# First x piece ahead of the patches, a six-deep ring for x, and earlier candidate statistics in an eight-core attention and deformable convolution kernel

## What was changed

The first piece of x is issued right behind `proj`, and the two patch loads follow it, ahead of the second piece. Units 0 and 1 run ahead of layer 0, so 30 units stand before or among the layers and two behind. The ring has six buffers. The candidates' statistics stand in VectorE's stream ahead of units 30 and 31 rather than behind unit 31. Waits are moved to match: the first matmul of `ps_y2` for the first patch (L408) waits for the statistics of units 0 and 1, and unit 2 now waits for the first patch's statistics, as unit 0 did. The count of matmuls, statistics and bytes is unchanged.

```diff
-        RING = 4
+        RING = 6
...
+        FIRST_UNITS = 2
         PLAN = {"project": 1, "half": 2, "logits": 2, "mix": 1, "update": 1}
...
         def schedule(unit, parts):
 
             u = 0
+            while u < FIRST_UNITS:
+                unit(u)
+                u += 1
             for l in range(LAYERS):
...
             parts("candidates", LAYERS)
             while u < UNITS:
+                if u == UNITS - 2:
+                    parts("statistics", LAYERS)
                 unit(u)
                 u += 1
...
                 sp.dma_start(proj[:, :, :], a["proj"]).then_inc(proj_loaded, 16)
-                sp.dma_start(patch, a["patches"][:, 0, :]).then_inc(patch_loaded, 16)
-                sp.dma_start(others[:, :, :], a["patches"][:, 1:, :]).then_inc(patch_loaded, 16)
                 for s in range(STEPS):
+                    if s == 1:
+                        sp.dma_start(patch, a["patches"][:, 0, :]).then_inc(patch_loaded, 16)
+                        sp.dma_start(others[:, :, :], a["patches"][:, 1:, :]).then_inc(patch_loaded, 16)
                     if s >= RING:
...
                     if u == 0:
+                        pe.wait_ge(w_in_loaded, 16)
+                        pe.wait_ge(blank, BLANK)
+                    elif u == FIRST_UNITS:
 
                         pe.wait_ge(cand_step, 1)
...
                             pe.wait_ge(weights_loaded, 16)
-                            pe.wait_ge(w_in_loaded, 16)
...
-                            pe.wait_ge(blank, BLANK)
+                            pe.wait_ge(y2_summed, FIRST_UNITS)
...
+                    elif name == "statistics":
+
+                        dve.wait_ge(cand_made, 1)
+                        for h in range(2):
+                            done = nc.vector.bn_stats(candstat[:, h, :], ps_k[:, h, :])
+                        link(done, cand_step, 3)
+                        link(nc.vector.bn_aggr(cand[:, 0, :], candstat[:, :, :]), cand_step, 4)
+                        link(nc.vector.tensor_tensor(cand[:, 0, 0:1], cand[:, 0, 0:1], ps_w, ALU.add), cand_step, 5)
 
                 schedule(unit, part)
-
-                dve.wait_ge(cand_made, 1)
-                for h in range(2):
-                    done = nc.vector.bn_stats(candstat[:, h, :], ps_k[:, h, :])
-                link(done, cand_step, 3)
-                link(nc.vector.bn_aggr(cand[:, 0, :], candstat[:, :, :]), cand_step, 4)
-                link(nc.vector.tensor_tensor(cand[:, 0, 0:1], cand[:, 0, 0:1], ps_w, ALU.add), cand_step, 5)
                 own_stats(STEPS - 1)
```

## The computation

```python
x = x of shape (4, 128, 128, 128)                    # float32, B C H W
# block 0: only the last 32x32 patch of each image is changed
y2 = conv1x1(x, Wf, bf); m2, v2 = y2.mean((2, 3)), y2.var((2, 3))      # over the whole image
for _ in range(4):
    stopped = stopped | ftest_decision(patch)         # F test of conv1x1(patch, Wf) against m2, v2
    patch = where(stopped, patch, attn(patch))        # Q, K, V by 1x1; softmax; 1x1; + patch
x = x.at[:, :, 96:, 96:].set(patch)
# block 1
xd = relu(group_norm(conv1x1(x, w1), g1, b1))         # 32 channels
out1 = deform_conv(xd, conv3x3(xd, w_off), w_def)
out = relu(group_norm(conv1x1(out1 + xd, w3), g3, b3)) + x
```

## The kernel as it stood

| | |
|---|---|
| time, median of 3 | 477.99 us (476.56 to 482.37) |
| profiled execution | 478.56 us, span of its slowest core (6) 476.8 us |
| spans of the cores | 459.2 to 476.8 us |
| mean granted clock, core 6 / the others | 0.792 / 0.815 to 0.855 |
| PE, DVE, ACT busy over the span | 79%, 49%, 41% |
| loads of x pieces | 16 x 1920 KB, median 13.0 us from issue to landing |
| load of `others` | 1536 KB, 12.3 us from issue to landing |
| `y2` matmuls, L356 | 256, 667 ns median, first start 26.3 us, last 135.9 us |

### Profiler output for the unedited kernel

How to read it: one execution, slowest core, us unless ns; L and a number is a source line. 1 busy time by engine, 2 the same in 40 slices (tenths; PEclk the granted TensorE clock), 3 DMA queues, 4 the chain that set the end, 5 groups by cost and what they waited for, 6 DMA issues and landing times. The chain is left out here.

```text
span 476.8 us, 18931 instructions; the slowest of 8 cores (459.2 to 476.8 us)
## 1 busy us (share of the span) xinstructions
PE 374.4 (79%) x8664; PEld 210.0 (44%) x8664; DVE 231.5 (49%) x502; ACT 197.8 (41%) x335; POOL 24.5 (5%) x34
## 2 busy tenths in 40 slices
PE   0876959999856175799999999999999995999200
PEld 0332334433322012464665755657565663677000
DVE  0224626474675234332275564756647563343272
ACT  1301302223204004442556675566657664555160
POOL 7000000000000200010000010100101000100000
PEclk9975877888875565555599998999999998589755
DMA  7997989597900335830013030120301007100037
GB/s 211 322 332 247 276 219 293 193 299 252 296 10 0 84 72 149 186 91 1 3 37 76 4 91 22 49 64 5 92 21 41 4 19 157 26 5 3 8 96 256
DMA packets 21477, 54.98 MB, mean 115 GB/s; under 512 B 5584, under 2 KB 8144, under 8 KB 20816
## 3 DMA queue, kind: packets, MB, share of 16 engines
q1 hardware_dynamic: 20960, 53.34, 38.9%
q10 hardware_dynamic: 432, 0.37, 0.3%
HBM read 40.78 MB, written 5.96 MB: 98 GB/s over the span
## 5 line engine op out<-in xcount | busy, mean ns | idle before, releaser
L906 PE MATMUL ps_taps<-hats,xt 32*32 32x252 f32 (+5 forms) x5760 | 144.1, 323 | 1.7 <-issue 1.6
L998 DVE SCALAR_TENSOR_TENSOR hats<-ps_py,hats 128x504 f32<-128x504 f32 (+1 forms) x160 | 90.7, 629 | 86.4 <-ACT hats L830 86.4
L906 PEld LDWEIGHTS ps_taps<-hats,xt 32*32 32x32 f32 x5760 | 114.9, 113 | 38.8 <-issue 34.4
L840 ACT ACTIVATE samples<-ps_taps 128x672 f32<-128x672 f32 (+1 forms) x80 | 54.7, 683 | 96.3 <-PE ps_taps L906 96.3
L823 ACT ACTIVATE dist<-ps_px,neg 128x504 f32<-128x504 f32 (+1 forms) x80 | 51.3, 642 | 36.0 <-PE ps_px L884 35.7
L830 ACT ACTIVATE hats<-dist,one 128x504 f32<-128x504 f32 (+1 forms) x80 | 49.7, 674 | 0.0
L884 PE MATMUL ps_px<-rows,selb 128*128 128x504 bf16 (+1 forms) x80 | 33.7, 421 | 12.7 <-issue 8.2
L356 PE MATMUL ps_y<-xr,w_in 128*32 128x480 f32 x256 | 41.1, 714 | 3.0 <-issue 1.6
L874 PE MATMUL ps_side<-shared,woffk 96*32 96x512 f32 x192 | 29.3, 755 | 12.5 <-DMA shared<-xd 12.5
L480 DVE BATCH_NORM_STATS2 y2stat<-ps_y 128x6 f32<-128x480 f32 x32 | 20.8, 657 | 20.6 <-PE ps_y L356 20.5
L375 PE MATMUL ps_k<-patch,proj 128*32 128x512 f32 x32 | 18.9, 724 | 14.1 <-DMA others<-in_patches 14.1
(11 more groups left out here) (192 smaller groups left out, 346.0 us busy)
## 6 DMA issues: line engine op xcount, KB each, us to landing
xr<-in_x SPq DMA_DIRECT2D x16, 1920.0 KB, 13.0
shared<-xd SPq DMA_DIRECT2D x96, 66.0 KB
out<-hh SPq DMA_DIRECT2D x16, 256.0 KB, 4.0
xres<-in_xown SPq DMA_DIRECT2D x2, 1280.0 KB, 12.5
offset_rows<-parts SPq DMA_DIRECT2D x32, 54.0 KB
rows<-offset_rows SPq DMA_DIRECT2D x8, 216.0 KB
others<-in_patches SPq DMA_DIRECT2D x1, 1536.0 KB, 12.3
shared<-in_xown SPq DMA_DIRECT2D x2, 768.0 KB, 8.6
```

What stands on the lines that cost most here:

```text
L840: nc.scalar.activation(samples[:, 2 * pair:2 * pair + 2, :, first:first + p], ps_s[:, 2 * pair:2 * pair + 2, 0:WROWS * K * p].rearrange("p ...
L906: mm = nc.tensor.matmul(ps_s[IC * j:IC * j + IC, g, lo * p:(hi + 1) * p], xt[own, row // WROWS % SLOTS, row % WROWS, t, part], taps[n][own ...
L998: nc.vector.scalar_tensor_tensor(hats[:, u % 2, m, own], ps_py[:, half, 0:n], 0.0, hats[:, u % 2, 0, own], towards, ALU.mult).then_inc(til ...
```

## Forecast, written ahead of the run

The prediction took TensorE and the load of x to bound the first phase in turns. About 9 us off the units' end, less 1.5 for attention-chain waits, plus 1.7 of tail, gave about 9 us: 469.0 us, range 462.0 to 477.0.

## Measured

The edit saved 1.2% of the run time.

The kernel after took 476.35 us in the median of its runs (471.14 to 483.39), the kernel before 480.18 us beside it (476.56 to 482.55). Some executions of either kernel are slower by some per cent at a lower granted clock, and the ratios here compare only the others, which for the kernel after took 471.14 to 471.62 us. The ratio is 0.9875 with a 95% interval of 0.9838 to 0.9913: about 6 us faster, within 2%. On another chip the same kernel gave 0.9941 (0.9885 to 0.9996), about 3 us. The profiled execution took 471.14 us; its slowest core, 7, has a span of 469.4 us.

The account below looks back on a forecast made before the run.

Parts of the forecast that it names:

- the 9 us of standstills that were to go: First phase, TensorE: later standstills, 14 - 5 = 9 us, vanish once TensorE alone sets the pace after layer 0.
- the sum: Whole kernel: 9 us off the units' end, less 1.5 for attention-chain waits, plus 1.7 of tail, about 9 us faster.
- the main term of the sum: First phase: later standstills of TensorE, put down to x, go; 14 - 5 = 9 us.
- A piece of x is missing where every engine stands still: At 36 to 38 and 64 to 68 us: engines wait for x; some 14 of TensorE's 17 us idle are for x.
- Six buffers recover about 9 us of lost transfer: At 40 to 60 and 80 to 100 us: ring of four loses 9 us of transfer; six buffers recover most.
- The patches land 6 us later, and the two units ahead fill 3.6 us of it: Phase start: patches land near 20, not 14.1 us; units 0 and 1 fill 3.6 us; layer 0 ends 4 us later.
- The candidates' statistics take 1.7 us out of the tail: Behind the units: the candidates' statistics, 139.20 - 137.46 = 1.7 us, leave VectorE's tail.
- The later standstills go, 9 us, and two units fewer stand at the end: After layer 0: TensorE alone sets the pace, 9 us of standstills go; two units fewer at the end save 3.6 us.

## Review

### Why the prediction was right in its time and wrong in its cause

The forecast was 469.0 us, about 9 us faster, with 462 to 477 as its range; the change made the kernel 1.25% faster (ratio 0.9875, 0.9838 to 0.9913), about 6 us, and 0.6% (0.9885 to 0.9996) when it ran once more on another chip. That the time fell into the range is luck: the 9 us of standstills that were to go did not go, and most of what was gained is not in the sum.

**The main cause.** The change moves the time so little because x was not what the first phase waited for. The last piece of x landed 11 us earlier (123.6 to 112.4 us, means of the cores), and TensorE ended the phase's matmuls on x (the units) 0.2 us earlier (131.17 to 130.93 us).

What it waited for was instructions. Inside the attention's logits, a row of 32x32 matmuls, it stood still for 12.7 us per core before and 12.8 us after, each time with "issue" as the releaser (the profile shows nothing that it waited for) and beside a transfer of 16384 bytes on the instruction queue. The standstills of over 0.7 us all end 2.2 to 3.0 us after such a transfer starts, and they stand at places of TensorE's stream that are whole multiples of 256 weight loads and matmuls apart, whatever work lies there; one of them (2.3 us per core) split the matmuls of one half piece of x before, and lies in the logits after.

With half of the logits' matmuls left out, four of 13 transfers went, the standstills in the logits fell from 12.7 to 2.5 us, and the units ended 16 us earlier (131.2 to 115.1 us), of which only 5.7 us are the removed matmuls' own time. With x loaded to a quarter from the fifth piece on and the instructions unchanged, the standstills of the second to fourth layer fell from 8.4 to 2.6 us per core. So they are refills of TensorE's instructions. That full DMA engines lengthen them is shown; that the refill's request waits behind packets of x is the reading that fits, as in these layers the transfer starts 0.5 to 1.4 us before TensorE stops with x thinned out, and with x in full as late as 2.8 us after it.

The Trainium skill, in "Runtime: NRT & Kernel Launch", section "Instruction fetch mechanics", says that an engine's instruction memory is refilled in blocks of 16 KiB, 256 instructions, by a DMA queue of its own, and that crossing a block is mostly hidden. The trace agrees on the block (16384 bytes, and 1024 matmul and weight-load records fewer for four transfers fewer); on "mostly hidden" it does not agree here, where a refill beside full DMA engines cost up to 5.2 us and TensorE stood still for over 0.7 us at 42 of the 104 refills of the eight cores.

**"A piece of x is missing where every engine stands still."** This step failed, and the main term of the sum with it. It was read from two facts, idle engines and full DMA engines, and not from what ended the wait. The waits of TensorE had no entry for x from the first patch matmul to the end of the phase's matmuls, in any core. The idle time was read rightly (about 17 us; 17.2 us on core 6), but none of it was for x, where 14 us were put down to it. In the kernel with half of the logits' matmuls, where TensorE does wait for x, the entry is there: "DMA xr<-in_x: 6.9, 4, 2.4". Pieces had landed 9 us and more ahead of their first matmul in the middle of the phase, and 3.2 us and more at the second and the last piece.

**"Six buffers recover about 9 us of lost transfer."** They did recover it: the DMA share between 40 and 60 us rose from 0.80 to 1.01, and the end of the load moved by 11 us. But the load's end was not the phase's. Six buffers alone gave a ratio of 0.994 (0.9891 to 0.9989), not the 0.98 that 9 us would be, and the logits still idled 13.1 us.

**"The patches land 6 us later, and the two units ahead fill 3.6 us of it."** The delay was right: the first patch matmul moved from 14.24 to 20.51 us, and 4.1 us of busy TensorE moved ahead of it. The end of layer 0 was forecast 4 us later and came 5.1 us later (the statistics that close it, 50.6 to 55.7 us). With 2.4 us less idle time outside the logits, 2.1 of it the split half piece above, this came out even. Undoing this part showed the same: six buffers and the earlier statistics without it gave 0.9929 (0.9878 to 0.9979), the whole change on the same chip 0.9941 (0.9885 to 0.9996). With four buffers it alone gave 1.0051 (0.9986 to 1.0116).

**"The candidates' statistics take 1.7 us out of the tail."** The direction was right; the tail became 1.1 us shorter (12.43 to 11.30 us). In the trace the last two units' statistics run behind the moved ones, which gives part of the 1.7 us back.

**"The later standstills go, 9 us, and two units fewer stand at the end."** The former is the term that failed: the standstills in the logits of the second to fourth layer fell from 8.4 to 6.6 us, those in the first layer's rose from 4.3 to 6.2 us. The two units at the end are the 4.1 us above, already spent on the delay.

**What stays open.** The tail's 1.1 us and the units' 0.2 us make 1.4 us of the 3 to 6 us measured (the first phase's factors were ready at 143.60 and 142.23 us). Even the 0.2 us are uncertain, as between executions TensorE's busy time in the phase moves by more than that with the granted clock. In the two profiled executions the rest of the program, whose code is the same, took 323.9 and 321.9 us, and in five other kernels' profiles 322.6 to 327.0 us. On the slowest core, which sets the time, 5.5 of 7.4 us of difference between those executions lay there. The runs don't tell whether the change has a part in that, so the source of most of the measured gain stays open.

### What to carry to other kernels

Before a standstill is put down to a load, look for the load in the waits: here "issue" between matmuls with no wait between them meant missing instructions, and a real wait for x was named as one. Counting the instructions ahead of each standstill shows it: the counts differ by multiples of 256. Compare when each piece landed with when it was first used; here pieces had landed at least 3 us ahead, and a ring of six alone gave 0.6% (0.1 to 1.1%) and no shorter standstills. Where a long row of tiny matmuls runs beside a heavy load, the number of instructions is the first thing to try to cut, and moving the load away from the row the second. Leaving out half of that row, and with it half of the sum, took 16 us off the phase here, while a load made gapless took off at most a few.

### What the runs showed of the hardware

- A refill of 16384 bytes for TensorE took 0.9 to 1.0 us as a transfer in most cases on core 6. A standstill of over 0.7 us for it ended 2.2 to 3.0 us after the transfer started, with much traffic or little. Of such standstills in the later layers' logits, those of the kernel before reached 5.2 us, at a DMA share of 0.95 to 1.0 in the longest. With x thinned to a quarter (DMA share 0.21 to 0.25 over 20 us) none was over 1.9 us.
- 13 refills fell into the phase in every core, before and after. The standstills for them lie multiples of 256 weight loads and matmuls apart, at the same places of the stream in every core. Most fell into the row of the shortest matmuls, but in six of the eight kernels one fell among the longer matmuls on x and stopped TensorE there too, for 1.5 to 5.0 us.
- Mean busy time of TensorE from the first patch matmul to the units' end varied from 94.4 to 99.2 us between kernels with the same instructions in that stretch (six buffers with and without the moved statistics), at a mean granted clock of 0.92 and 0.86. That is more than what this change moved in the phase.
